# One exponential over two score banks in a cross-attention kernel

## The edit

One ScalarE instruction now takes the exponential of two adjacent banks (128 x 1024) into two adjacent slots of `pt`, and counts once. It waits for both scores. TensorE's waits on that count go by pairs: an even score waits for the pair that used its banks (one pair back with two banks, three pairs back with six), an odd score has no wait of its own.

```diff
 def group(unit, following):
-    done = b * E_BATCH1 + G * pv_before(unit)
+    done = b * (E_BATCH1 // 2) + G // 2 * pv_before(unit)
...
-                depth = 2 if following else 6
-                if n >= depth:
-                    pe.wait_ge(s["exp1_done"], done + n - depth + 1)
+                depth = 1 if following else 3
+                if n % 2 == 0 and n // 2 >= depth:
+                    pe.wait_ge(s["exp1_done"], done + n // 2 - depth + 1)
...
 def values1(unit, k, done, tiles):
-    pe.wait_ge(s["exp1_done"], done + G * (k + 1))
+    pe.wait_ge(s["exp1_done"], done + G // 2 * (k + 1))
...
 def exps1(unit):
-    for n in range(G * nk):
-        sc.wait_ge(s["qk1_done"], base + n + 1)
+    for n in range(0, G * nk, 2):
+        sc.wait_ge(s["qk1_done"], base + n + 2)
         if n % G == 0:
             sc.wait_ge(s["pv1_done"], tiles + max(n // G - 1, 0) + 1)
-        sc.activation(pt[:, n % 8, :], ps[:, score_bank(unit, n), :], ACT.Exp, scale=DH1 ** -0.5) \
+        o = score_bank(unit, n)
+        sc.activation(pt[:, n % 8:n % 8 + 2, :], ps[:, o:o + 2, :], ACT.Exp, scale=DH1 ** -0.5) \
           .then_inc(s["exp1_done"], 1)
```

## The computation

```python
sim = jnp.einsum('bihd,bjhd->bhij', q, k) * scale      # scale = 16 ** -0.5
attn = jax.nn.softmax(sim, axis=-1)
out = jnp.einsum('bhij,bjhd->bihd', attn, v).reshape(Bq, Nq, D)
return linear(out, ow, ob)
```

## Baseline

| what | value |
|---|---|
| time, median of 3 runs | 3325.07 us (3322.05 to 3331.39) |
| span of the profiled execution, inside the range of the three runs | 3329.0 us |
| PE (TensorE) busy | 2899.2 us, 87% |
| DVE (VectorE) busy | 2271.4 us, 68% |
| ACT (ScalarE) busy | 1238.3 us, 37% |
| exponentials of line 896 | 1088, mean 640 ns, idle before them 311.2 us |
| score matmuls of line 754 | 1088 |
| granted clock, 740 to 760 us / 760 to 780 us | 1.00 / 0.74 |

### Profiler output for the unedited kernel

One profiled execution on the slowest core, in us unless ns is written; L12 is line 12 of the kernel. 1 busy time (PEld: TensorE's weight loads), 2 busy tenths in 40 slices (PEclk: granted clock), 3 DMA queues, 4 the chain that ended last, 5 costly groups with the idle time before them and its releaser, 6 DMA issues.

```text
span 3329.0 us, 41759 instructions
## 1 busy us (share of the span) xinstructions
PE 2899.2 (87%) x12388; PEld 1697.3 (51%) x12388; DVE 2271.4 (68%) x3919; ACT 1238.3 (37%) x2228; POOL 358.8 (11%) x252
## 2 busy tenths in 40 slices
PE   4899997789799998778889999769989999977897
PEld 3677762222477775222257777322236777722224
DVE  3798856776378875668638885668835888566762
ACT  0233324267133342426513332334642333242671
POOL 3894000200000000020000000002000000002000
PEclk7899997789899998769989999787889999977898
DMA  7000003311000002213010000231201000023210
GB/s 235 13 4 5 0 7 84 64 35 21 30 7 6 3 1 69 47 38 55 1 33 7 6 0 3 75 65 25 42 1 33 7 6 0 18 72 64 35 21 26
DMA packets 89636, 105.26 MB, mean 32 GB/s; under 512 B 13862, under 2 KB 78187, under 8 KB 89136
## 3 DMA queue, kind: packets, MB, share of 16 engines
q1 hardware_dynamic: 88944, 102.52, 13.2%
q0 software_dynamic: 512, 0.53, 0.1%
HBM read 79.00 MB, written 23.47 MB: 31 GB/s over the span
## 4 chain that ended last, share of the span: by engine, by line
PE 69%; DVE 12%; issue 7%; SPq 4%; ACT 3%; DMA 3%; POOL 0%; ACTq 0%; DVEq 0%; POOLq 0%
PE ps L754 7%; PE ps L724 6%; PE ps L773 6%; PE ps L816 4%; PE ps L611 3%; PE ps L582 3%; PE ps L583 3%; PE ps L614 3%; PE ps L612 3%; PE ps L615 3%; PE ps L613 3%; PE ps L568 3%; PE ps L599 3%; PE ps L603 3%; PE ps L602 3%
## 5 line engine op out<-in xcount | busy, mean ns | idle before, releaser
L896 ACT ACTIVATE pt<-ps 128x512 f32<-128x512 f32 x1088 | 587.8, 640 | 311.2 <-PE ps L754 310.2
L1133 DVE TENSOR_REDUCE nmp<-ps 128x1 f32<-128x401 f32 x1024 | 508.6, 566 | 141.9 <-PE ps L724 141.3
L724 PE MATMUL ps<-ks,qs 96*128 96x401 bf16 (+1 forms) x1280 | 462.4, 419 | 125.9 <-DMA qs<-scr_q 68.2
L840 ACT ACTIVATE pt<-ps 128x512 f32<-128x512 f32 x416 | 248.6, 598 | 847.7 <-PE ps L603 781.1
L754 PE MATMUL ps<-qs,ks 104*128 104x512 bf16 x1088 | 411.5, 415 | 51.4 <-DVE qs L1142 21.8
L1017 DVE TENSOR_TENSOR acc<-acc,pt 128x512 f32<-128x512 f32 x384 | 276.1, 719 | 210.2 <-ACT ph L841 200.9
L754 PEld LDWEIGHTS ps<-qs,ks 104*128 104x128 bf16 x1088 | 102.6, 101 | 458.9 <-ACT pt L896 325.4
L773 PE MATMUL ps<-pt,vg 128*32 128x512 f32 x2176 | 313.8, 642 | 11.6 <-ACT pt L896 11.6
L1019 DVE TENSOR_TENSOR pl<-pt,ph 128x512 fp32r<-128x512 f32 x416 | 301.3, 724 | 0.0
L724 PEld LDWEIGHTS ps<-ks,qs 96*128 96x128 bf16 x1280 | 132.9, 105 | 324.2 <-DVE nmp L1133 94.4
L990 DVE TENSOR_REDUCE nmp<-ps 128x1 f32<-128x402 f32 x512 | 269.5, 566 | 7.5 <-PE ps L583 4.5
(11 more groups left out here) (209 smaller groups left out, 4243.5 us busy)
## 6 DMA issues: line engine op xcount, KB each, us to landing
scr_kx<-stk SPq DMA_DIRECT2D x8, 1201.5 KB, 5.1
ks<-scr_kx SPq DMA_DIRECT2D x96, 100.1 KB, 3.5
ks<-scr_kx SPq DMA_DIRECT2D x96, 100.0 KB, 5.1
abuf<-scr_a SPq DMA_DIRECT2D x34, 256.0 KB, 2.6
ks<-scr_k SPq DMA_DIRECT2D x96, 64.0 KB, 3.0
qs<-scr_q SPq DMA_DIRECT2D x96, 64.0 KB, 2.8
qs<-scr_qx SPq DMA_DIRECT2D x96, 64.0 KB, 2.8
cn<-in_ctx SPq DMA_DIRECT2D x5, 1152.0 KB
```

The lines of the kernel that those rows point to most:

```text
L724: pe.matmul(bank(4 + n % 4, kn), qs[p][0:MROW, i, span(P * q, P)], ks[p][0:MROW, i, span(k0, kn)], start=True, stop=True).then_inc(s["w1_f ...
L896: sc.activation(pt[:, n % 8, :], ps[:, score_bank(unit, n), :], ACT.Exp, scale=DH1 ** -0.5) \
L1133: dve.tensor_reduce(dst, ps[:, 4 + n % 4, 0:m], AX.X, ALU.max, negate=True) \
```

## Timing with the edit

| | before | after |
|---|---|---|
| time, median of 4 runs | 3327.32 us (3322.05 to 3331.39) | 3481.85 us (3476.08 to 3483.69) |
| span of the profiled execution | 3329.0 us | 3474.3 us |
| mean granted clock | 0.893 | 0.895 |
| exponentials of the 16-head attentions | 1088 of 512, mean 640 ns | 544 of 1024, mean 1023 ns |
| TensorE idle before score matmuls | 51.4 us | 239.5 us |

A forecast was written before the change was run, and what follows sets the result against it. TensorE's order of work was taken to bound two-bank tiles, ScalarE the last groups. Losses of 125, 29 and some 10 us, less 7 us back, gave about +150 us: 3474 us, range 3430 to 3525, chance of slower 0.94.

The forecast's parts named there:

- TensorE's order of work sets the tile: Two-bank groups: a 3.31 us tile follows TensorE's order; the third score goes at about 690.0 instead of 689.18, 0.82 us lost.
- 0.8 us a cross tile: Cross attention, two-bank groups: 156 tiles lose 0.8 us each, 125 us; nearer 1 us with two maximum matmuls before the second score.
- The first tiles: Tiles without maximum matmuls to cover a wait: some 10 us added, most of it vanishing in the wait for stacked queries.
- 0.6 us a self tile: Self attention, two-bank groups: 48 tiles lose 0.6 us each, 29 us, as VectorE's maxima already pace part of them.
- The last group of each attention: Six banks, paced by ScalarE: perhaps 0.1 us a tile gained over 68 tiles, 7 us back.
- The clock might fall with TensorE's idle time: Whole kernel: a lower clock from TensorE's larger idle share would enlarge the loss; the range's upper half allows for it.
- +150 us: Whole kernel: the summed loss, about +150 us, for a forecast time of 3474 us.

## Afterwards

### Why the prediction was right

A tile is the four score matmuls of 128 keys and their values; a group is four heads of an attention, with 4 such tiles in self and 13 in cross attention. Three of the four groups of each attention have two score banks.

**The main cause of the outcome, shown.** With only two score banks, the paired exponential makes them come free together and later, and TensorE, which sets the pace there, stands still for it: the third score of a cross tile goes 1.98 us after the first instead of 1.16, and TensorE's idle time ahead of score matmuls rises from 51.4 to 239.5 us. Handing the banks back in pairs, with one exponential per score, cost 73 us; starting the first exponential of each two only when both scores are there, with one exponential per score, cost 89 us; the whole change costs about 154 us. With four score banks (and maxima cut to a quarter of their columns, so that VectorE doesn't set the pace) the same paired exponential left the kernel at 3299.4 us, 0.8% faster than the kernel before. The groups that had had two score banks took 720.6 us in it, against 881.7 in the changed kernel and 727.6 before. The shorter maxima weren't tried with two score banks; but TensorE's wait for VectorE ahead of the maxima's weight loads had not grown with the change (94.4 us before, 90.8 after), so it wasn't the loss.

Point by point:

- *TensorE's order of work sets the tile, and the third score's wait is what the change lengthens by 0.82 us.* Right: 1.16 us became 1.98 us. The length of the new instruction, read from another ScalarE instruction of 1024 elements (1.02 us), was 1.023 us on average.
- *0.8 us a cross tile, nearer 1 us where two maximum matmuls stand ahead of the second score.* Right: tiles went from 3.31 to 4.03 us and from 3.21 to 4.20. The cross groups with two banks took 112 us more over four batches, first tiles and all; forecast were 125 us, and a share of 10 for the first tiles of both attentions.
- *The first tiles, with no maximum matmuls to cover a wait, add some 10 us, as most of it vanishes in the wait for the stacked queries.* The place was right and the size wrong: in a cross group the first two tiles lost 1.43 and 0.98 us, and the third, where the next group's stacked queries and keys are waited for, gave 1.53 back. Together they lost 0.88 us, less than half of the 2.4 us that three tiles at 0.8 make. So in the cross groups that wait hid part of the plain 0.8 too, and nothing came on top.
- *0.6 us a self tile, 29 us, as VectorE's maxima already pace part of them.* Too small: the self groups took 42.1 us more, 0.88 us for each of 48 tiles. By place in the group the tiles lost 1.43, 0.33, 1.03 and 0.73 us. Only the second, in which the next group's stacked queries are waited for before and after, lost little; VectorE's pace hid hardly anything of the others.
- *The last group of each attention, with six banks for its scores and paced by ScalarE, gives 7 us back.* Wrong: these groups took 121.4 us after and 120.7 before. A row of 41 exponentials without a break in 20.20 us, in the trace before, looked like an engine at its limit, but 0.493 us x 4 is 1.97 us, which is TensorE's own time for a tile (four scores and the values of four heads, without a gap). ScalarE was nearly full and kept step with it: at the start of the group, where scores already lay there, its exponentials went 0.48 us apart, 1.91 us for four. A cheaper exponential gained nothing there; each of these groups even lost 0.09 us near its start, where the first pair's exponential waits for both scores.
- *The clock might fall with TensorE's idle time.* Over the kernel it did not: the mean granted clock was 0.895 after and 0.893 before. Stretches of 0.85 us of waiting inside a tile left the cross attention of the first batch at 0.94 (before 0.91); its self attention was at 0.80 (before 0.83).
- *+150 us.* Measured: +154.5 us. The terms were 125, 29, 10 and -7, 157 together, rounded down to 150; the traces have 112 + 42.1 + 0.7 = 154.8. So the sum came close partly by luck: 13 us too few in the self groups and 8 in the last groups were set off by 23 too many in the cross groups and first tiles. In the two profiled executions the rest of the kernel also took 9.5 us less: 3.7 in the steps from one self group to the next, 5.1 between a cross attention and the next batch's self attention, where the change alters nothing. No run here settles why.

The Trainium skill, page "ScalarE: Activation LUTs", section "Rules for kernel authors", budgets about 0.3 us for each activation that takes its bias as a [128,1] pointer operand, and about 0.83 ns for each element. The slope agrees with this case: 1023 ns for 1024 elements and 597 ns (median) for 512 make 0.83 ns an element. The exponentials of this kernel are given no bias, and their fixed part comes out at about 0.17 us (597 - 512 x 0.83). Back to back, two single exponentials took 1.08 us against 1.02 for the pair, so that merging them saved 0.06 us of ScalarE's time.

### What to carry to other kernels

Merging two small instructions saves the engine that runs them a fixed cost each; it costs the engine that feeds them a longer turn-round of the buffers: the later start, plus the later hand-back. Count the buffers in units of the merged instruction before you merge: two banks with a two-bank reader are a single buffer, and here the next scores could not overlap with its reading. The saving is worth something only where the merging engine ends the last wait, and an unbroken row of its instructions doesn't show that; compare its pace with the time of the other engine's full cycle.

### What the runs showed of the hardware

- A 128x1024 exponential over two PSUM banks took 1023 ns, single ones 592 ns at least, yet two singles back to back took 1.08 us and long runs went at 0.48 to 0.49 us each: consecutive ScalarE instructions overlap (at 0.48 us apart, single ones lasted 0.59 us and more each), so the mean duration of one overstates what a merge can save.
- The values of two heads (four matmuls of 32 columns) held TensorE for 0.98 us, those of four heads (eight) for 1.00 us. The Trainium skill, page "TensorEngine Tiling (Array Packing)", section "Tiling Modes", says that different tiles can run matmuls in parallel; by that the four heads' column tiles run side by side and a split in two costs as much again, and the trace agrees.
- With one exponential per score, and four banks for the scores and only two for the maxima, two were too few for the maxima's matmuls and VectorE's reductions: cross tiles, 3.21 or 3.31 us before, took 4.00 us, and TensorE's weight loads of the maxima then waited 353.7 us for VectorE against 94.4 us with four banks for the maxima.
